# Squares of y on ScalarE in place of VectorE's statistics, in the dense stage of a two-layer graph kernel

## The chip, the cores and the metric

The kernel runs on one core of one Trainium2 chip. The metric is the device time of one execution in microseconds (us), lower is better; the time of a version is the median of several runs.

## The reference, cut to what matters

100,000 nodes with 128 features each pass through two graph layers over 25,000 edges. A node that no edge points to needs no attention and no aggregation, so most of the result is dense work per node. The kernel's dense stage does this for all nodes, as if none had an edge; later stages recompute the nodes that have some. Cut to the layer norm that the change touches:

```python
def layernorm(x, g, b, eps=1e-05):
    mu = jnp.mean(x, axis=-1, keepdims=True)
    var = jnp.var(x, axis=-1, keepdims=True)
    return (x - mu) * jax.lax.rsqrt(var + eps) * g + b
...
beta = jax.nn.sigmoid(jnp.concatenate([he, node_emb, he - node_emb], axis=-1) @ W_beta)
he = beta * node_emb + (1.0 - beta) * he
h = layernorm(he, ln1_g, ln1_b)
out = jax.nn.relu(h @ W_ff1) @ W_ff2
return layernorm(out + he, ones, zeros)        # y = out + he
...
x = x + _L0_gnn_ref(relu(layernorm(x)), ...)
x = x + _L1_gnn_ref(relu(layernorm(x)), ...)   # without edges: x plus a constant row
```

The last layer norm of the first layer needs the variance of y per node. In the kernel y has mean zero by construction (the residual is the normed row, and the second weight matrix is centred, w2_c), so the variance is also the sum of the squares of y divided by 128.

## The kernel before

The kernel has three stages, one after the other: the dense stage over all nodes (which also gathers and prepares the edges), a stage over edges, and a stage that writes the touched nodes. The change lies in the dense stage.

The dense stage takes 1024 nodes at a time (a group, 98 in all): 128 partitions by 8 nodes by 128 features, two nodes interleaved as a pair, so that reading one node has a stride of two. Every engine has a program of its own: a list of pieces, each with a lag. In tick n an engine does each piece in the order of its list, for group n minus the lag. Semaphores between engines hold the order of the data; an engine that waits lets nothing behind it pass. Pieces named EACH run every tick, pieces named SPARSE (the edges) every second one. A tick in which TensorE does the logits (L905), with the ticks of the other engines that go with it, is called even here, the one in which it does the products (L897 to L900) odd. From the fourth round on, the ticks are the body of a loop of eight.

The pieces around the change, by engine, with their lines in the kernel before:
- ScalarE: the roots of x (L821, L823, d_roots), the hidden layer's Relu per half (L856, d_hidden, two of 128x512), the normed rows d_un (L840, d_normed, eight of 128x128), and the roots of y (L864, L866, d_roots_of_y), last in the list. In odd ticks two reciprocals (L807, L810) stand between L840 and L864.
- VectorE: the residual per half, which makes y (L731, d_residual, four of 128x128), the statistics of x (L675) and of the clipped rows v (L686), the statistics of y (L742, d_stats_of_y, four instructions, one for each pair of nodes), in odd ticks the statistics of gathered rows (L187 to L204), and, first in the next tick, the result (L752, d_result, which needs the roots of y).
- TensorE: the transposes of d_un (L925, per half), the down projection (L950, per half, whose half 1 needs that residual half 0 is done) and the up projection (L937, per half); and the logits (L905) in even ticks, which need a product of VectorE (L624).

y lies in d_y, which has two slots, as has d_un. d_un is written by L840, read by the transposes and the residual, and written again two groups later:

```python
act.wait_ge(d_nmt_done, a.done())
after(act, d_y_done[1], a.done(2))
for j in range(TD):
    last = act.activation(d_un[:, s, j], node(d_v[:, s], j), ACT.Identity, bias=..., scale=...)
```

Of the kernel before, what the change touches and what calls it, by code (L numbers as in the profile page):

```python
# [124 lines left out]
def build(nc, x, x_pairs, attrT, fT, w_col, w_row, src_col, dst_col, next_col, src_row, dst_row,  # L125
# [23 lines left out]
    with ctx:  # L149
# [162 lines left out]
        def fsb(name, shape, dt=F32):  # L312
# [3 lines left out]
            for n in sizes.values():  # L316
# [56 lines left out]
        d_out = fsb("d_out", [P, U, TD, D])  # L373
        d_xbn, d_vbn, d_ybn = (fsb("d_" + n, [P, 2, PAIRS * 6]) for n in ("xbn", "vbn", "ybn"))
        (d_lnx, d_rstd, d_dot, d_arg0, d_arg, d_ex, d_exp1, d_beta, d_scale, d_scale2, d_uvar, d_ln, d_rinv, d_t, d_nmt, d_lny,
# [5 lines left out]
         d_exp1_done, d_beta_done, d_scale_done, d_scale2_done, d_uvar_done, d_ln_done, d_rinv_done, d_t_done, d_nmt_done,  # L381
         d_un_done, d_ybn_done, d_lny_done, d_rstdy_done, d_xc_done, d_out_done) = named("d", (
             "xbn_done v_done vbn_done prod_done dot_done arg0_done arg_done lnx_done rstd_done ex_done exp1_done beta_done "
             "scale_done scale2_done uvar_done ln_done rinv_done t_done nmt_done un_done ybn_done lny_done rstdy_done xc_done "
             "out_done"))
# [9 lines left out]
        def node(tile, j):  # L395
            return by_pair(tile)[:, j // 2, :, j % 2]
# [64 lines left out]
        with nc.Block() as block:  # L461
# [102 lines left out]
            def _(dve):  # L564
# [170 lines left out]

                def d_stats_of_y(a):

                    s = a.slot(2)
                    dve.wait_ge(d_y_done[0], a.done())
                    dve.wait_ge(d_y_done[1], a.done())  # L740
                    for q in range(PAIRS):
                        last = dve.bn_stats(d_ybn[:, s, q * 6:(q + 1) * 6], d_y[:, s, q * 2 * D:(q + 1) * 2 * D])  # L742
                    last.then_inc(d_ybn_done, 1)

                def d_result(a):
# [5 lines left out]
                    for j in range(TD):  # L751
# [6 lines left out]
                                   (EACH, 1, d_gates), (EACH, 0, d_stats), (EACH, 3, d_residual(1)), (EACH, 1, d_shift),  # L758
                                   (SPARSE, 7, f_denominators), (SPARSE, 4, f_normed), (EACH, 0, d_clipped), (EACH, 3, d_stats_of_y),
                                   (SPARSE, 3, f_stats)], (1, 5, 2 * T), ROUND)  # L760

            @block.scalar
            def _(act):
# [70 lines left out]
                def d_normed(a):  # L834

                    s = a.slot(2)
                    act.wait_ge(d_nmt_done, a.done())
                    after(act, d_y_done[1], a.done(2))
                    for j in range(TD):
                        last = act.activation(d_un[:, s, j], node(d_v[:, s], j), ACT.Identity, bias=d_nmt[:, s, j:j + 1],  # L840
                                              scale=d_t[:, s, j:j + 1])
                    last.then_inc(d_un_done, 1)
# [8 lines left out]
                def d_hidden(e):  # L851
# [6 lines left out]
                    return step  # L858

                def d_roots_of_y(a):  # L860

                    s = a.slot(2)
                    act.wait_ge(d_ybn_done, a.done())
                    act.activation(d_lny[:, s], stat(d_ybn[:, s], 2), ACT.Ln, scale=1.0 / D, bias=eps_col[:, 0:1]).then_inc(d_lny_done, 1)  # L864
                    act.wait_ge(d_lny_done, a.done())
# [3 lines left out]
                                   (SPARSE, 7, f_exps), (SPARSE, 5, f_relus), (SPARSE, 4, f_roots), (EACH, 2, d_hidden(0)),  # L869
                                   (EACH, 1, d_roots_of_u), (EACH, 2, d_transposed(1)), (EACH, 0, d_roots), (EACH, 2, d_hidden(1)),  # L870
                                   (EACH, 1, d_normed), (SPARSE, 7, f_reciprocals), (EACH, 3, d_roots_of_y)], (1,), ROUND)

# [721 lines left out]
```

## Time and profile before

| what | value |
|---|---|
| runs of before, us | 4256.32, 4270.79, 4270.03 (median 4270.03) |
| profiled execution, us | 4274.86 |
| its span, us | 4273.1 |
| its mean granted TensorE clock | 0.695 of full speed |
| busy over the span: TensorE, VectorE, ScalarE, GpSimd | 68%, 69%, 43%, 50% |

A span is the time from the first to the last instruction. Busy shares are means over all three stages. In the rows below PE is TensorE's matmul, PEld its weight load, DVE VectorE, ACT ScalarE and POOL GpSimd; an L with a number is a line of the kernel before; "room" is the large tile of which the dense stage's tiles are parts, "bank" is PSUM. PEclk is the granted TensorE clock, where 1.00 is 2.4 GHz and 0.50 is 1.2 GHz. "[2.98 <-ACT room L866]" says that the engine stood idle for 2.98 us before the instruction, and that the instruction of L866 on ScalarE ended it; "issue" stands where nothing in the profile explains the idle time.

### The profile page before, as it was taken

How to read it: one execution, taken by the hardware profiler on the slowest of the kernel's cores; microseconds unless marked ns; L12 is line 12 of the kernel's file. 1: busy time of each engine (PE TensorE's matmuls, PEld its weight loads, DVE VectorE, ACT ScalarE, POOL GpSimd, SP SyncE). 2: the span in 40 equal slices, each digit the busy share in tenths (PEclk: the TensorE clock that was granted, in tenths of full speed). 3: DMA queues.
4: the chain of work that ended last, by engine and by line, in shares of the span. 5: the costliest groups of instructions: out<-in, count | busy, mean ns of one | idle time of the engine just before them, and what ended most of it. 6: DMA issues, size and time to landing. Idle time of an engine off the chain costs nothing. (4 is left out here: it accounts for less than half of the span.)

```text
span 4273.1 us, 50478 instructions
## 1 busy us (share of the span) xinstructions
PE 2917.2 (68%) x11374; PEld 1994.6 (47%) x11374; DVE 2931.9 (69%) x9721; ACT 1855.3 (43%) x4708; POOL 2140.6 (50%) x1733
## 2 busy tenths in 40 slices
PE   5677677767666677666766588888888887434343
PEld 3444444444444444444443477666666676222221
DVE  6888887877878787878886687777777874111111
ACT  4444444444444443444443455555555553222222
POOL 4433343433333333333331266666666666788887
PEclk9778777877878787877787566566666655555555
DMA  6422222222222222222220233233332321233333
GB/s 230 181 80 73 85 76 66 72 77 70 71 65 84 65 77 65 82 67 77 64 76 32 71 60 67 56 58 65 60 57 57 68 56 17 29 31 31 31 31 29
DMA packets 232544, 289.51 MB, mean 68 GB/s; under 512 B 119233, under 2 KB 145656, under 8 KB 229158
## 3 DMA queue, kind: packets, MB, share of 16 engines
q1 hardware_dynamic: 147078, 198.64, 15.5%
q0 software_dynamic: 81536, 62.76, 10.2%
q10 hardware_dynamic: 3744, 26.36, 1.6%
q14 instruction: 157, 1.29, 0.1%
q8 instruction: 29, 0.48, 0.0%
HBM read 153.61 MB, written 135.74 MB: 68 GB/s over the span
## 5 line engine op out<-in xcount | busy, mean ns | idle before, releaser
L550 POOL TENSOR_TENSOR room<-room,wb_row 128x1024 f32<-128x1024 f32 x98 | 195.1, 1991 | 1317.8 <-DVE room L683 1317.8
L950 PE MATMUL bank<-w_c,room 128*128 128x128 f32 x3136 | 607.9, 375 | 245.2 <-DVE room L731 245.2
L950 PEld LDWEIGHTS bank<-w_c,room 128*128 128x128 f32 x3136 | 584.7, 287 | 256.3 <-issue 256.3
L937 PE MATMUL bank<-room,w_g 128*128 128x512 f32 x784 | 473.5, 735 | 9.9 <-ACT room L848 9.2
L450 POOL DMA_INDIRECT room<-in_x_dram,room x392 | 410.5, 1047 | 104.4 <-issue 98.5
L856 ACT ACTIVATE room<-bank,z_bias 128x512 f32<-128x512 f32 x392 | 246.0, 678 | 452.0 <-PE bank L937 452.0
L925 PE MATMUL bank<-ident,room 128*128 128x128 f32 x784 | 158.0, 336 | 329.4 <-ACT room L840 329.4
L752 DVE SCALAR_TENSOR_TENSOR room<-room 128x128 f32<-128x128 f32 x784 | 216.6, 348 | 213.3 <-ACT room L866 167.7
L731 DVE SCALAR_TENSOR_TENSOR room<-room,bank 128x128 f32<-128x128 f32 x784 | 219.2, 341 | 181.2 <-PE bank L950 181.2
L1120 POOL DMA_INDIRECT agg<-room x196 | 311.2, 1588 | 61.8 <-issue 56.0
L1142 POOL DMA_INDIRECT out_dram<-room x196 | 307.8, 1571 | 66.9 <-issue 58.9
L1508 PE MATMUL bank<-room 128*128 128x64 f32 (+1 forms) x1568 | 339.8, 388 | 0.0
L925 PEld LDWEIGHTS bank<-ident,room 128*128 128x128 f32 x784 | 105.3, 167 | 484.3 <-ACT room L840 394.3
L840 ACT ACTIVATE room<-room 128x128 f32<-128x128 f32 x784 | 317.3, 493 | 0.0
L1508 PEld LDWEIGHTS bank<-room 128*128 128x128 f32 x1568 | 315.4, 297 | 0.0
L937 PEld LDWEIGHTS bank<-room,w_g 128*128 128x128 f32 x784 | 174.4, 248 | 187.4 <-issue 172.0
L187 DVE BATCH_NORM_STATS2 room<-room 128x6 f32<-128x128 f32 x1176 | 249.0, 277 | 5.0 <-POOL room L1085 1.7
L1290 DVE SCALAR_TENSOR_TENSOR room<-room,ssp_b 128x512 f32<-128x512 f32 x49 | 36.8, 751 | 309.6 <-ACT room L1418 309.6
L815 ACT ACTIVATE room<-room 128x8 f32<-128x8 f32 x98 | 20.5, 210 | 526.6 <-DVE room L700 526.6
L454 POOL DMA_INDIRECT out_dram<-room x196 | 196.6, 1003 | 91.6 <-POOL room L1107 45.9
L557 POOL TENSOR_TENSOR room<-room,c_row 128x1024 f32<-128x1024 f32 x98 | 233.8, 2385 | 0.0
L450 POOL DMA_INDIRECT room<-agg,room x196 | 201.7, 1029 | 62.2 <-issue 60.7
(192 smaller groups left out, 6614.4 us busy)
## 6 DMA issues: line engine op xcount, KB each, us to landing
room<-in_x_pairs_dram SPq DMA_DIRECT2D x98, 512.0 KB, 4.2
out_dram<-room SPq DMA_DIRECT2D x98, 512.0 KB, 4.6
agg<-zeros ACTq DMA_DIRECT2D x25, 1024.0 KB, 7.5
room<-in_dst_row_dram SPq DMA_DIRECT2D x49, 256.5 KB, 4.1
room<-in_attrT_dram SPq DMA_DIRECT2D x49, 256.0 KB
xd_dram<-room SPq DMA_DIRECT2D x49, 256.0 KB, 2.9
q_dram<-room SPq DMA_DIRECT2D x49, 256.0 KB, 3.1
room<-q_dram SPq DMA_DIRECT2D x49, 256.0 KB, 2.7
```

What stands on the lines that cost most here:

```text
L187: last = dve.bn_stats(self.bn[:, s, j], src[:, j])
L450: pool.indirect_dma_start(to, None, dram, bass.IndirectOffsetOnAxis(ap=index, axis=0), bounds_check=last_row, oob_is_err=False).then_inc(s ...
L557: pool.tensor_tensor(d_xc[:, k].rearrange("p (q t d) -> p q t d", q=PAIRS, t=2), by_node(d_x[:, k]), c_b_pairs, ALU.add)\
L731: last = dve.scalar_tensor_tensor(node(d_y[:, s], j), d_un[:, s, j], d_root[:, a.slot(U), j:j + 1], tiles(D_O)[:, j - e * T], ALU.mult, AL ...
L840: last = act.activation(d_un[:, s, j], node(d_v[:, s], j), ACT.Identity, bias=d_nmt[:, s, j:j + 1], scale=d_t[:, s, j:j + 1])
L856: last = act.activation(d_rz[:, e * H2 + h], bank[:, D_Z + h], ACT.Relu, bias=z_bias[:, h:h + 1])
L925: last = pe.transpose(bank[:, D_TR, j * P:(j + 1) * P], d_un[:, s, e * T + j], ident[:])
L937: last = pe.matmul(bank[:, D_Z + h], w1_g[:, h * P:(h + 1) * P], d_unT[:, e], start=True, stop=True)
L950: last = pe.matmul(tiles(D_O)[:, j], d_rz[:, e * H2 + h, j * P:(j + 1) * P], w2_c[:, h], start=(h == 0), stop=(h == H2 - 1))
L1120: pool.indirect_dma_start(agg, bass.IndirectOffsetOnAxis(ap=b_agg_idx[:, k, j:j + 1], axis=0), b_tot[:, s, j], None, bounds_check=AGG_ROWS ...
L1142: pool.indirect_dma_start(out, bass.IndirectOffsetOnAxis(ap=c_lead[:, k, j:j + 1], axis=0), c_res[:, k, j], None, bounds_check=N - 1, oob_ ...
L1508: last = pe.matmul(tots[:, i, 0:w], b_eq[:, s, j * R + i * P:j * R + (i + 1) * P], b_xij[:, s, j, 0:w], start=(j == 0), stop=(j == T - 1))
```

## The change

VectorE's piece d_stats_of_y is taken out, with its tile d_ybn and its semaphore. ScalarE gets two pieces d_squares, one for each half of four nodes: each squares the rows of y into d_un, which nobody reads any more for this group, and writes the sum over the features into d_sumsq. Half 0 stands after the roots of x, half 1 between hidden half 1 and the normed rows. d_normed now waits for the squares of two groups before (they write the same slot of d_un), and the roots of y wait for both squares and read the sums.

```diff
-                def d_stats_of_y(a):
-
-                    s = a.slot(2)
-                    dve.wait_ge(d_y_done[0], a.done())
-                    dve.wait_ge(d_y_done[1], a.done())
-                    for q in range(PAIRS):
-                        last = dve.bn_stats(d_ybn[:, s, q * 6:(q + 1) * 6], d_y[:, s, q * 2 * D:(q + 1) * 2 * D])
-                    last.then_inc(d_ybn_done, 1)
-
...
-                                   (SPARSE, 7, f_denominators), (SPARSE, 4, f_normed), (EACH, 0, d_clipped), (EACH, 3, d_stats_of_y),
+                                   (SPARSE, 7, f_denominators), (SPARSE, 4, f_normed), (EACH, 0, d_clipped),
                                    (SPARSE, 3, f_stats)], (1, 5, 2 * T), ROUND)
...
                     act.wait_ge(d_nmt_done, a.done())
-                    after(act, d_y_done[1], a.done(2))
+                    after(act, d_squares_done[0], a.done(2))
+                    after(act, d_squares_done[1], a.done(2))
...
+                def d_squares(e):
+                    def step(a):
+                        s = a.slot(2)
+                        act.wait_ge(d_y_done[e], a.done())
+                        for j in range(e * T, (e + 1) * T):
+                            last = act.activation(d_un[:, s, j], node(d_y[:, s], j), ACT.Square, accum_out=d_sumsq[:, s, j:j + 1])
+                        last.then_inc(d_squares_done[e], 1)
+                    return step
+
                 def d_roots_of_y(a):
 
                     s = a.slot(2)
-                    act.wait_ge(d_ybn_done, a.done())
-                    act.activation(d_lny[:, s], stat(d_ybn[:, s], 2), ACT.Ln, scale=1.0 / D, bias=eps_col[:, 0:1]).then_inc(d_lny_done, 1)
+                    act.wait_ge(d_squares_done[0], a.done())
+                    act.wait_ge(d_squares_done[1], a.done())
+                    act.activation(d_lny[:, s], d_sumsq[:, s], ACT.Ln, scale=1.0 / D, bias=eps_col[:, 0:1]).then_inc(d_lny_done, 1)
...
-                                   (EACH, 1, d_roots_of_u), (EACH, 2, d_transposed(1)), (EACH, 0, d_roots), (EACH, 2, d_hidden(1)),
-                                   (EACH, 1, d_normed), (SPARSE, 7, f_reciprocals), (EACH, 3, d_roots_of_y)], (1,), ROUND)
+                                   (EACH, 1, d_roots_of_u), (EACH, 2, d_transposed(1)), (EACH, 0, d_roots), (EACH, 3, d_squares(0)), (EACH, 2, d_hidden(1)),
+                                   (EACH, 3, d_squares(1)), (EACH, 1, d_normed), (SPARSE, 7, f_reciprocals), (EACH, 3, d_roots_of_y)], (1,), ROUND)
```

ScalarE in the second half of an even tick, before: the copy of the transposes (L848), the roots of x, hidden half 1, the normed rows, the roots of y.

```order
L848 ACTIVATE room<-bank 128x512
L821 ACTIVATE room<-room,eps_col 128x8
L823 ACTIVATE room<-room 128x8
L856 ACTIVATE room<-bank,z_bias 128x512 x2
L840 ACTIVATE room<-room 128x128 x8
L864 ACTIVATE room<-room,eps_col 128x8
L866 ACTIVATE room<-room 128x8
```

The same place in the changed kernel, where the lines are L842 for the copy, L814 and L816 for the roots of x, L859 for the squares, L850 for hidden half 1, L834 for the normed rows and L868, L870 for the roots of y:

```order
L842 ACTIVATE room<-bank 128x512
L814 ACTIVATE room<-room,eps_col 128x8
L816 ACTIVATE room<-room 128x8
L859 ACTIVATE room<-room 128x128 x4
L850 ACTIVATE room<-bank,z_bias 128x512 x2
L859 ACTIVATE room<-room 128x128 x4
L834 ACTIVATE room<-room 128x128 x8
L868 ACTIVATE room<-room,eps_col 128x8
L870 ACTIVATE room<-room 128x8
```

Four squares came ahead of hidden half 1, and four between it and the normed rows.

VectorE at the end of an odd tick, before: the clipped rows and their statistics (L683, L686), the statistics of y (L742), the statistics of the gathered rows (L187 and its combination), and the result as the first piece of the next tick (L752).

```order
L683 TENSOR_TENSOR room<-room 128x1024
L686 BN_STATS room<-room 128x6 x4
L742 BN_STATS room<-room 128x6 x4
L187 BN_STATS room<-room 128x6 x8
L197 TENSOR_TENSOR room<-room 128x8
L198 TENSOR_TENSOR room<-room 128x8
L200 SCALAR_TENSOR_TENSOR room<-room 128x8
L201 SCALAR_TENSOR_TENSOR room<-room 128x8
L204 SCALAR_TENSOR_TENSOR room<-room 128x8
L752 SCALAR_TENSOR_TENSOR room<-room 128x128 x8
```

The same place in the changed kernel, where L683 is L685, L686 is L688 and L752 is L745:

```order
L685 TENSOR_TENSOR room<-room 128x1024
L688 BN_STATS room<-room 128x6 x4
L187 BN_STATS room<-room 128x6 x8
L197 TENSOR_TENSOR room<-room 128x8
L198 TENSOR_TENSOR room<-room 128x8
L200 SCALAR_TENSOR_TENSOR room<-room 128x8
L201 SCALAR_TENSOR_TENSOR room<-room 128x8
L204 SCALAR_TENSOR_TENSOR room<-room 128x8
L745 SCALAR_TENSOR_TENSOR room<-room 128x128 x8
```

The four statistics of y are gone; everything else on VectorE keeps its order.

## Rows read from the trace of the kernel before

**Rows 1.** Busy time by stretch: dense stage, even tick, turn; columns in the header.

```profile
core 0: us, PE busy (x) PEld busy (x) DVE busy (x) ACT busy (x) POOL busy (x), PEclk, DMA share, GB/s
60.00:2310.00 2250.00, 1566.90 (x5786) 992.07 (x5786) 1828.68 (x5472) 1011.73 (x2537) 810.88 (x571) 0.79 0.25 80
1214.50:1225.50 11.00, 9.80 (x34) 4.17 (x34) 9.63 (x34) 4.07 (x11) 1.69 (x1) 0.87 0.03 11
1265.20:1280.30 15.10, 13.95 (x34) 6.42 (x34) 9.96 (x36) 3.72 (x10) 2.02 (x2) 0.61 0.00 1
```

**Rows 2.** Groups by line, 60 to 2310 us: busy us, mean ns | idle before <-releaser.

```profile
L950 PE MATMUL bank<-w_c,room 128*128 128x128 f32 x3104 | 602.3, 375 | 245.2 <-DVE room L731 245.2
L840 ACT ACTIVATE room<-room 128x128 f32<-128x128 f32 x766 | 310.1, 493 | 0.0
L752 DVE SCALAR_TENSOR_TENSOR room<-room 128x128 f32<-128x128 f32 x777 | 214.7, 349 | 213.3 <-ACT room L866 167.7 <-issue 45.3
L925 PE MATMUL bank<-ident,room 128*128 128x128 f32 x768 | 154.2, 335 | 310.3 <-ACT room L840 310.3
```

**Rows 3.** Timeline of ScalarE, even tick: start us, us, operation, count [idle before].

```profile
1224.38 1.27 ACT L856 ACTIVATE room<-bank,z_bias 128x512 f32<-128x512 f32 x2 [6.03 <-PE bank L937]
1225.54 3.24 ACT L840 ACTIVATE room<-room 128x128 f32<-128x128 f32 x8
...
1229.00 0.21 ACT L866 ACTIVATE room<-room 128x8 f32<-128x8 f32 x1
```

**Rows 4.** Timeline of VectorE where the odd tick begins.

```profile
1229.25 2.19 DVE L752 SCALAR_TENSOR_TENSOR room<-room 128x128 f32<-128x128 f32 x8 [2.98 <-ACT room L866]
```

**Rows 5.** Timeline of TensorE: waits in an even tick and after a turn.

```profile
1207.70 0.66 PE L925 MATMUL bank<-ident,room 128*128 128x128 f32 x4 [1.92 <-ACT room L840]
...
1214.55 1.02 PE L905 MATMUL bank<-room,head_of 128*8 128x512 f32 x2 [0.90 <-DVE room L624]
...
1228.83 1.11 PE L925 MATMUL bank<-ident,room 128*128 128x128 f32 x4 [4.49 <-ACT room L840]
...
1265.18 1.87 PE L905 MATMUL bank<-room,head_of 128*8 128x512 f32 x2 [6.86 <-DVE room L624]
```

**Rows 6.** Timeline of VectorE, odd tick and the loop's turn.

```profile
1240.36 1.11 DVE L731 SCALAR_TENSOR_TENSOR room<-room,bank 128x128 f32<-128x128 f32 x4
...
1245.41 1.12 DVE L731 SCALAR_TENSOR_TENSOR room<-room,bank 128x128 f32<-128x128 f32 x4 [1.70 <-PE bank L950]
...
1259.99 2.19 DVE L752 SCALAR_TENSOR_TENSOR room<-room 128x128 f32<-128x128 f32 x8 [5.69 <-issue]
```

**Rows 7.** Timeline of ScalarE, the same odd tick.

```profile
1247.79 1.27 ACT L856 ACTIVATE room<-bank,z_bias 128x512 f32<-128x512 f32 x2 [2.72 <-PE bank L937]
...
1253.70 0.21 ACT L866 ACTIVATE room<-room 128x8 f32<-128x8 f32 x1
```

**Rows 8.** Timelines of VectorE and ScalarE, ends of two other odd ticks.

```profile
827.73 0.21 ACT L866 ACTIVATE room<-room 128x8 f32<-128x8 f32 x1
...
828.84 0.17 DVE L204 SCALAR_TENSOR_TENSOR room<-room 128x8 f32<-128x8 f32 x1
...
1205.75 1.39 DVE L742 BATCH_NORM_STATS2 room<-room 128x6 f32<-128x256 f32 x4
1207.06 1.63 DVE L187 BATCH_NORM_STATS2 room<-room 128x6 f32<-128x128 f32 x8
...
1209.13 0.21 ACT L866 ACTIVATE room<-room 128x8 f32<-128x8 f32 x1
...
1209.40 0.17 DVE L204 SCALAR_TENSOR_TENSOR room<-room 128x8 f32<-128x8 f32 x1
```

**Rows 9.** Line L752: total us and number of its waits of one kind.

```profile
  issue: 45.3, 9
```

**Rows 10.** Groups by line in the whole run: columns as in rows 2.

```profile
L1418 ACT ACTIVATE room<-room,half_col 128x512 f32<-128x512 f32 x49 | 35.3, 721 | 1.6
L1416 ACT ACTIVATE room<-room 128x512 f32<-128x512 f32 x49 | 30.7, 627 | 0.0
L1171 DVE DVE_READ_ACCUMULATOR room<-room,wb_row 128x1 f32 x196 | 15.0, 77 | 0.0
```

More of the change, by code:

```diff
@@ L373, in build @@
         d_out = fsb("d_out", [P, U, TD, D])
-        d_xbn, d_vbn, d_ybn = (fsb("d_" + n, [P, 2, PAIRS * 6]) for n in ("xbn", "vbn", "ybn"))
+        d_xbn, d_vbn = (fsb("d_" + n, [P, 2, PAIRS * 6]) for n in ("xbn", "vbn"))
+        d_sumsq = fsb("d_sumsq", [P, 2, TD])
+        d_squares_done = ring("d_squares_done", HALVES)
         (d_lnx, d_rstd, d_dot, d_arg0, d_arg, d_ex, d_exp1, d_beta, d_scale, d_scale2, d_uvar, d_ln, d_rinv, d_t, d_nmt, d_lny,
@@ L381, in build @@
          d_exp1_done, d_beta_done, d_scale_done, d_scale2_done, d_uvar_done, d_ln_done, d_rinv_done, d_t_done, d_nmt_done,
-         d_un_done, d_ybn_done, d_lny_done, d_rstdy_done, d_xc_done, d_out_done) = named("d", (
+         d_un_done, d_lny_done, d_rstdy_done, d_xc_done, d_out_done) = named("d", (
              "xbn_done v_done vbn_done prod_done dot_done arg0_done arg_done lnx_done rstd_done ex_done exp1_done beta_done "
-             "scale_done scale2_done uvar_done ln_done rinv_done t_done nmt_done un_done ybn_done lny_done rstdy_done xc_done "
+             "scale_done scale2_done uvar_done ln_done rinv_done t_done nmt_done un_done lny_done rstdy_done xc_done "
              "out_done"))
```

## The prediction

> **What bounds the kernel now.** I read the page's busy row first, then busy time by stage, then the waits grouped by line inside the stage that the diff touches, and last the timeline of ScalarE, VectorE and TensorE over two ticks. The dense stage fills the first 2310 us of the span. VectorE is its busiest engine, 1828.68 us of 2250, against 1566.90 for TensorE and 1011.73 for ScalarE [rows 1]. But 81% is not full, so the reader should look for what ends VectorE's idle time. L752 (the result, first piece of a VectorE tick) waited 167.7 us for ScalarE's L866, the roots of y; L925 (TensorE's transposes) waited 310.3 us for ScalarE's L840; TensorE's down projection L950 waited 245.2 us for VectorE's residual L731 [rows 2]. ScalarE, the least busy of the three, is waited for in two of the three. So the stage is a loop over all three engines, and what counts is which part of each engine's tick lies in the loop.
>
> Ticks alternate, since the sparse pieces run every second tick. At the end of an **even** tick ScalarE does hidden half 1 (L856) at 1224.38, as soon as TensorE's up projection lets it, then eight activations of d_un (L840), then the roots of y (L864, L866), which end at 1229.21 [rows 3]. VectorE had finished its last piece, the statistics of y (L742), and waited 2.98 us for those roots until 1229.25; TensorE waited 4.49 us for L840 [rows 4, 5]. So everything stands behind ScalarE there. In the **odd** tick that follows, VectorE goes from L752 to its residual half 0 at 1240.36, and that releases TensorE's down projection of half 1, the wait of L950 above [rows 2, 6]. Then TensorE works, and ScalarE's hidden half 1, L840 and roots end the tick at 1253.91 [rows 7].
>
> At the end of the odd tick VectorE and ScalarE arrive almost together. In one such place VectorE's last instruction ended at 1209.57 and the roots at 1209.34; in another 829.01 and 827.94 [rows 8]. VectorE is 0.23 to 1.07 us the later. And where the program's loop of eight ticks turns, VectorE idles 5.69 us by "issue" before L752 [rows 6]; L752 has nine such waits in the run [rows 9].
>
> **What goes.** Four BATCH_NORM_STATS2 per tick on VectorE. They take 1.39 us merged, and the next instruction starts 1.31 us after them (1205.75 to 1207.06) [rows 8], so a tick of VectorE shortens by 1.31 us. At the end of an even tick this only lengthens the 2.98 us wait, so it is worth nothing there. At the end of an odd tick VectorE reaches its last instruction 1.31 us earlier, and can use it only until it meets ScalarE.
>
> **What comes.** Eight Square activations of 128x128 per tick on ScalarE, each with a sum, four between d_roots and hidden half 1, four between hidden half 1 and L840.
> The first four lie in idle time: ScalarE waits 6.03 us before hidden half 1 in the even tick and 2.72 us in the odd one, and the residual of half 0 that they need was done before: at 1241.47, where that wait of 2.72 us begins at 1245.07 [rows 3, 6, 7]. Cost nothing; if that cover went, they would cost as much as the second four.
> The second four are not covered: residual half 1 is done well before (1246.53 against L856's end at 1249.06) [rows 6, 7], so they don't wait, but L840 stands behind them, and the roots of y and TensorE's transposes behind L840. No queue of DMAs is behind them in these ticks.
>
> Price of one Square: L840 is of the same shape and reads with the same stride, 493 ns with two column operands (bias and scale); a column costs 721 less 627, 94 ns (L1418 against L1416, alike but for the bias column); Square has none, so 493 - 188 = 305 ns [rows 2, 10]. Eight L840 take 3.24 us [rows 3], so each follows (3.24 - 0.49)/7 = 0.39 us after the other, an overlap of 0.10; Squares would follow at 0.20 us. The sum of a row must also be read out. VectorE does that with an instruction of its own, 77 ns (L1171, READ_ACCUMULATOR) [rows 10]; no trace row shows it on ScalarE. Lower bound 0.08 us, upper bound a small instruction of ScalarE, L866 at 0.21 [rows 3]; I take 0.14, halfway. Four pairs then take 4 x 0.34 = 1.36 us. L840 writes the buffer (d_un) into which the Squares write, and waits for their semaphore, so the overlap of 0.10 is lost and a little more. **S = 1.5 us** per tick; bounds 4 x 0.28 = 1.1 with no such loss, and 4 x (0.305 + 0.21) + 0.1 = 2.2 with no overlap at all.
>
> **Sum.** 98 ticks, 49 of each kind. Every even end pays S: 49 x 1.5 = 73.5. At an odd end without a turn of the loop, ScalarE comes 1.5 later, VectorE was 0.65 later than ScalarE (the middle of 0.23 and 1.07) and its gain is useless: 1.5 - 0.65 = 0.85, times 40 = 34. TensorE there has 1.92 us of waiting ahead of L925 and again 0.90 ahead of L905 [rows 5], where it waits for VectorE, so VectorE's delay is the one that counts. At the nine turns VectorE sets the start alone (1259.99 against roots at 1253.91), and its 1.31 us is a gain: -11.8. Together +96 us. As a formula: 89 S - 38, so 60 at S = 1.1 and 158 at S = 2.2. The sum is made on the profiled execution, 4274.86 us with a span of 4273.1, and gives 4371 for it; the median of the runs, 4270.03, lies 4.8 us under that execution, so the forecast is 4371 - 5 = **4366 us**, from 4330 to 4428 by S alone. The edge stages (2310 us on) hold nothing of the change. The moved offsets of small tiles and the one semaphore more I cost at nothing.
>
> **Rivals.**
> *The clock goes down too.* TensorE's idle time grows by the same time that the ticks grow. In the even tick ahead of L840 it ran from L905 at 1214.55 for 11.0 us, with a granted clock of 0.87 (mostly 2.4 GHz, partly 1.2); after the 6.86 us wait at a turn the same work took 15.1 us at 0.61, mostly at 1.2 GHz [rows 1, 5]. If the longer idle end of the odd tick (1.92 plus 1.5) costs half of that difference in 40 even ticks: 40 x 2.05 = 82 more, **4448 us**. Against it: the work right after that wait has slack before L905, and the wait at L905 itself becomes shorter. The Trainium skill ("TensorE: Matmul & The Clock Gate", What's actually happening) says that the throttled clock is the default and that activity releases it; the row at 0.61 after idle time agrees.
> *Most of it is absorbed.* S at 1.1 gives +60; and at the turns TensorE's wait ahead of L905 shrinks from 6.86 by 1.31 and by the 1.1 that L925 starts later, to about 4.4 us, after which the clock may be higher: 9 x (15.1 - 11.0) = 37 less. **4293 us**, the edge of no change.
> *VectorE is the bound: faster.* If the Squares of half 1 delayed nothing, because L840 or hidden half 1 turned out not to be the last at the tick's end, S is 0 and the formula gives -38: **4232 us**; the point from which it decides is S below 38/89 = 0.43 us, that is 0.11 per Square with its sum. For it: VectorE's 81% and the odd ends, where it was the later. Against: the waits on L866 and L840 in every even tick. The Trainium skill ("Perfetto Trace Analysis", Identifying the Most-Contended Engine) says that the engine with the highest occupancy is the most contended and to be relieved first; by that 98 x 1.31 = 128 us would go, 4142 us. Here its idle time ends on ScalarE, so I give it little.
>
> **Chances.** The sum 0.66, clock 0.15, absorbed 0.12, VectorE bound 0.07. No change means within 0.5%, 21 us, about what a measurement of this kernel can tell. The faster case gives 0.07; half of the absorbed case falls within 21 us, with a little of the clock's play, 0.07; slower 0.86. The range: 4295 leaves out the faster case and a part of the absorbed one, 4440 leaves out the upper half of the clock case, while Squares that don't overlap at all (4428) are inside.
>
> **What would show it.** L742 is gone, and VectorE's waits for the roots of y rise from 167.7 us by 49 x (1.5 + 1.31) = 138 at even ends and 40 x (1.5 + 1.31 - 0.65) = 86 at odd ones, to about 390 us. TensorE's wait for L840 rises from 310.3 by about 98 x 1.5, to some 455 us. ScalarE's wait before hidden half 1 falls by the first Squares' time. Squares stand at 0.30 us each, with a separate readout row, and L840 starts 1.5 us after hidden half 1 ends. The stage from 60 us ends some 96 us later, and the stages behind it take as long as before. A pair of Square and readout above 0.5 us, or below 0.15, would break the size; an L925 that no longer waits for L840, the mechanism; a granted clock of the stage other than 0.79 by more than 0.02, the sum's assumption that TensorE's work keeps its time.

## The result and the profile after

The changed kernel is slower. It takes 4381.24 us (median of 4 runs, 4375.91 to 4392.72) against 4270.41 for the kernel before in the same session: ratio 1.0263, 95% interval 1.0221 to 1.0305, or 111 us more. The forecast was 4366 us, 96 more, with a range of 4295 to 4440. The profiled execution took 4376.34 us, with a span of 4374.6 against 4273.1.

The line numbers have moved. In the changed kernel hidden half 1 is L850 (L856 before), the normed rows L834 (L840), the roots of y L868 and L870 (L864, L866), the Squares L859, the result L745 (L752), the residual L733 (L731), the transposes L929 (L925), the down projection L954 (L950), the up projection L941 (L937) and the logits L909 (L905).

The stretches of the changed kernel, with the columns of [rows 1]: the dense stage, now to 2410 us, everything behind it, and the work that follows one turn of the loop, from the logits to the start of the normed rows.

```profile
core 0: us, PE busy (x) PEld busy (x) DVE busy (x) ACT busy (x) POOL busy (x), PEclk, DMA share, GB/s
60.00:2410.00 2350.00, 1577.64 (x5796) 1003.31 (x5796) 1770.16 (x5091) 1254.86 (x4088) 802.78 (x570) 0.77 0.24 77
2410.00:4374.00 1964.00, 1339.08 (x5508) 1001.20 (x5508) 1062.83 (x4140) 822.87 (x2117) 1302.57 (x1128) 0.58 0.29 48
1318.80:1332.40 13.60, 11.02 (x35) 4.42 (x34) 9.04 (x32) 6.54 (x26) 3.71 (x2) 0.83 0.00 1
```

Most of the loss lies in the dense stage: its last roots of y end 91 us later (2309.74 against 2400.77). From there to the end the profiled execution takes 10.5 us more than the kernel before (1973.8 against 1963.4), though the change leaves the program there as it was. These 10.5 us come bit by bit in the edge stage: the changed kernel is 91 us behind where that stage begins, and 101 where it ends (3647 us in the kernel before). With the same eight Squares e3 takes 1963.7 us for this part and f2 1966.4, e1 1976.8, so the 10.5 us are not shown to belong to the change. VectorE's busy time in the dense stage fell by 58 us, from the 1828.68 of [rows 1]. ScalarE's rose by 243, from 1011.73. The kernel got longer all the same, because the waits grew. The groups by line of the changed kernel from 60 to 2410 us, columns as in [rows 2]:

```profile
L954 PE MATMUL bank<-w_c,room 128*128 128x128 f32 x3104 | 595.6, 372 | 249.6 <-DVE room L733 249.6
L834 ACT ACTIVATE room<-room 128x128 f32<-128x128 f32 x765 | 309.9, 488 | 10.9
L859 ACT ACTIVATE room<-room 128x128 f32<-128x128 f32 x776 | 234.4, 308 | 8.6 <-DVE room L733 8.6
L859 ACT ACTIVATION_READ_ACCUMULATOR room<-room 128x1 f32 x776 | 148.2, 191 | 0.0
L745 DVE SCALAR_TENSOR_TENSOR room<-room 128x128 f32<-128x128 f32 x784 | 216.2, 348 | 385.8 <-ACT room L870 341.2 <-issue 44.6
L929 PE MATMUL bank<-ident,room 128*128 128x128 f32 x768 | 165.9, 354 | 446.8 <-ACT room L834 446.8
```

Compare with [rows 2]: VectorE's wait for the roots of y doubled, from 167.7 to 341.2 us, and TensorE's wait for the normed rows grew from 310.3 to 446.8. Both end on ScalarE. The wait of the down projection for VectorE's residual, the one that the lighter VectorE might have shortened, stayed (245.2 before, 249.6 now).

What ScalarE does between hidden half 1 and the normed rows stands in its timeline, odd tick, columns as in [rows 3]:

```profile
1253.00 1.27 ACT L850 ACTIVATE room<-bank,z_bias 128x512 f32<-128x512 f32 x2 [1.48 <-PE bank L941]
1254.16 0.31 ACT L859 ACTIVATE room<-room 128x128 f32<-128x128 f32 x1
1254.37 0.20 ACT L859 ACTIVATION_READ_ACCUMULATOR room<-room 128x1 f32 x1
1254.46 0.31 ACT L859 ACTIVATE room<-room 128x128 f32<-128x128 f32 x1
...
1255.07 0.31 ACT L859 ACTIVATE room<-room 128x128 f32<-128x128 f32 x1
1255.28 0.19 ACT L859 ACTIVATION_READ_ACCUMULATOR room<-room 128x1 f32 x1
1255.58 3.24 ACT L834 ACTIVATE room<-room 128x128 f32<-128x128 f32 x8
```

From the start of hidden half 1 to the start of the normed rows is now 2.58 us. It was 1.16 (1224.38 to 1225.54 in [rows 3]), so the step in between costs S = 1.42 us. A pair of Square and readout takes 0.30 us from start to start: the readout is recorded with 0.19, but the next Square starts 0.09 to 0.10 after it.

To see where the loss of the dense stage arises, take the end of each roots of y as the end of a tick and measure from one end to the next (means of ticks 9 to 95, from the two ScalarE timelines):

| interval that ends with | number | before, us | after, us | change, each | change, all |
|---|---|---|---|---|---|
| an even tick, no turn of the loop in it | 35 | 20.93 | 21.80 | +0.87 | +30.5 |
| an odd tick | 43 | 24.39 | 26.16 | +1.78 | +76.5 |
| an even tick, with a turn of the loop in it | 8 | 31.00 | 27.71 | -3.3 | -26.3 |
| the even tick eight after the last turn | 1 | 23.13 | 20.38 | -2.8 | -2.8 |

The loop turns eight times: of the nine waits in [rows 9], eight are 5.4 to 5.8 us long, and the ninth, at 500 us, is 0.21. With 13 us from the ticks ahead of these, the table's sum is the 91 us of the dense stage. An even and an odd interval belong together, since a delay at the odd end lengthens the odd interval and shortens the next. A pair without a turn costs 0.87 + 1.78 = 2.65 us more. A pair with one gains: -3.3 + 1.78 = -1.5.

At the turn the loss of the odd end is won back. Two things that can do it stand in the timelines of the changed kernel's TensorE, ScalarE and VectorE at one turn (columns as in [rows 3]):

```profile
1315.05 3.78 PE L941 MATMUL bank<-room,w_g 128*128 128x512 f32 x4 [3.35 <-ACT room L842]
1318.77 1.62 PE L909 MATMUL bank<-room,head_of 128*8 128x512 f32 x2
...
1308.53 0.21 ACT L870 ACTIVATE room<-room 128x8 f32<-128x8 f32 x1
1313.42 0.60 ACT L789 ACTIVATE room<-bank 128x512 f32<-128x512 f32 x1 [4.68 <-issue]
...
1313.58 2.19 DVE L745 SCALAR_TENSOR_TENSOR room<-room 128x128 f32<-128x128 f32 x8 [5.46 <-issue]
```

First, VectorE stalls at the turn as it did (5.46 us, 5.69 in [rows 6]). The roots end at 1308.74, and VectorE starts 4.84 us later, where it was 6.08 (1253.91 to 1259.99 in [rows 6, 7]); so 1.24 of what ScalarE lost was free there. Second, ScalarE now stalls as well, 4.68 us ahead of L789, and this holds TensorE's up projection back to where TensorE used to idle: 3.35 us of waiting before the up projection, and none before the logits, where [rows 5] have 6.86. The stretch from the logits to the normed rows then ran at a granted clock of 0.83 in 13.60 us, of which 1.42 are the Squares. In [rows 1] it took 15.1 at 0.61, so the old work in it gained 2.9 us.

### The profile page after: what moved, and what is told of

Its sections match the earlier page's. It is cut to its first block and busy times, and to the rows that moved or that the text cites. A ratio compares the mean times of both kernels' runs of the same rounds, so it can differ in the third digit from the quotient of the medians.

```text
span 4374.6 us, 51654 instructions
## 1 busy us (share of the span) xinstructions
PE 2937.0 (67%) x11374; PEld 2017.5 (46%) x11374; DVE 2865.6 (66%) x9329; ACT 2101.0 (48%) x6276; POOL 2135.9 (49%) x1733
## 5 line engine op out<-in xcount | busy, mean ns | idle before, releaser
L954 PE MATMUL bank<-w_c,room 128*128 128x128 f32 x3136 | 601.2, 372 | 249.6 <-DVE room L733 249.6
L954 PEld LDWEIGHTS bank<-w_c,room 128*128 128x128 f32 x3136 | 582.5, 286 | 261.6 <-issue 261.6
L941 PE MATMUL bank<-room,w_g 128*128 128x512 f32 x784 | 487.8, 754 | 35.5 <-ACT room L842 35.2
L929 PE MATMUL bank<-ident,room 128*128 128x128 f32 x784 | 169.7, 355 | 465.9 <-ACT room L834 465.9
L745 DVE SCALAR_TENSOR_TENSOR room<-room 128x128 f32<-128x128 f32 x784 | 216.2, 348 | 385.8 <-ACT room L870 341.2
L850 ACT ACTIVATE room<-bank,z_bias 128x512 f32<-128x512 f32 x392 | 246.2, 678 | 339.2 <-PE bank L941 339.2
L929 PEld LDWEIGHTS bank<-ident,room 128*128 128x128 f32 x784 | 112.9, 177 | 610.6 <-ACT room L834 514.9
L1512 PE MATMUL bank<-room 128*128 128x64 f32 (+1 forms) x1568 | 352.5, 399 | 0.0
L1512 PEld LDWEIGHTS bank<-room 128*128 128x128 f32 x1568 | 328.2, 308 | 0.0
L733 DVE SCALAR_TENSOR_TENSOR room<-room,bank 128x128 f32<-128x128 f32 x784 | 219.2, 341 | 160.7 <-PE bank L954 160.7
L834 ACT ACTIVATE room<-room 128x128 f32<-128x128 f32 x784 | 317.6, 488 | 11.0
L941 PEld LDWEIGHTS bank<-room,w_g 128*128 128x128 f32 x784 | 178.3, 253 | 218.5 <-issue 179.1
L187 DVE BATCH_NORM_STATS2 room<-room 128x6 f32<-128x128 f32 x1176 | 249.6, 277 | 7.8 <-issue 2.8
L859 ACT ACTIVATE room<-room 128x128 f32<-128x128 f32 x784 | 236.8, 308 | 8.6 <-DVE room L733 8.6
```

The costliest lines, as they stand in the source:

```text
L187: last = dve.bn_stats(self.bn[:, s, j], src[:, j])
L850: last = act.activation(d_rz[:, e * H2 + h], bank[:, D_Z + h], ACT.Relu, bias=z_bias[:, h:h + 1])
L859: last = act.activation(d_un[:, s, j], node(d_y[:, s], j), ACT.Square, accum_out=d_sumsq[:, s, j:j + 1])
L929: last = pe.transpose(bank[:, D_TR, j * P:(j + 1) * P], d_un[:, s, e * T + j], ident[:])
L941: last = pe.matmul(bank[:, D_Z + h], w1_g[:, h * P:(h + 1) * P], d_unT[:, e], start=True, stop=True)
L954: last = pe.matmul(tiles(D_O)[:, j], d_rz[:, e * H2 + h, j * P:(j + 1) * P], w2_c[:, h], start=(h == 0), stop=(h == H2 - 1))
```

## Experiments

All of them use the medians of several runs, with the kernel before run beside them. In three batches the kernel before took 4274.0 us (e1 to e4), 4272.28 (f1 to f4) and 4269.85 (g1 to g4). The theory at the outset: the second four Squares delay everything behind them by S at each tick's end, and the statistics taken from VectorE give a little back. The rival: other costs (the clock, readouts, a wait that nobody costed) carry the loss.

### e1: both halves' Squares ahead of hidden half 1

```diff
-  (EACH, 3, d_squares(0)), (EACH, 2, d_hidden(1)), (EACH, 3, d_squares(1)), (EACH, 1, d_normed), ...
+  (EACH, 3, d_squares(0)), (EACH, 3, d_squares(1)), (EACH, 2, d_hidden(1)), (EACH, 1, d_normed), ...
```

> Same work as the changed kernel, but the second four Squares stand ahead of hidden half 1, beside the first four, and no longer between it and the normed rows. Theory (what costs is the 1.42 us that ScalarE's second Squares put into the tick's last chain): the delay goes; 89 S - 38 with S near 0.1 to 0.2 (the odd tick leaves 1.48 us of wait for 1.2 us of Squares) gives 4270 - 20 to - 30 us, 4240 to 4255. Rival (any extra work on ScalarE costs, wherever it stands, 240 us of busy time in all): still near 4380. Rival (the loop's turn, where ScalarE now idles 4.68 us by issue, is what costs): also near 4380, as the body has as many instructions.

Measured: 4304.84 us, ratio 1.0049 (1.0022 to 1.0077). That is 76 us less than the changed kernel, so the place of the second Squares was most of the loss. TensorE's wait for the normed rows fell back near its old value, and the normed rows start right behind hidden half 1 again:

```profile
L929 PE MATMUL bank<-ident,room 128*128 128x128 f32 x768 | 162.1, 348 | 327.8 <-ACT room L834 327.8
```

```profile
1263.77 0.32 ACT L859 ACTIVATE room<-room 128x128 f32<-128x128 f32 x1 [0.30 <-DVE room L733]
...
1264.99 1.24 ACT L850 ACTIVATE room<-bank,z_bias 128x512 f32<-128x512 f32 x2
1266.13 3.25 ACT L834 ACTIVATE room<-room 128x128 f32<-128x128 f32 x8
```

But the kernel did not come out below the kernel before, as it had to if VectorE's 1.31 us per odd end were worth something. It stayed 31 us above.

### e2: VectorE's statistics dropped, and nothing in their place

```diff
-  (EACH, 0, d_clipped), (EACH, 3, d_stats_of_y), (SPARSE, 3, f_stats)
+  (EACH, 0, d_clipped), (SPARSE, 3, f_stats)
...
-  act.wait_ge(d_ybn_done, a.done())
-  act.activation(d_lny[:, s], stat(d_ybn[:, s], 2), ACT.Ln, ...)
+  act.wait_ge(d_y_done[1], a.done())
+  act.activation(d_lny[:, s], stat(d_vbn[:, s], 2), ACT.Ln, ...)
```

The roots are taken of the statistics of v, so the variance of y is not computed.

> The kernel before without VectorE's statistics of y and without any Squares; the roots of y read the statistics of v instead, so the variance of y is left out of the computation. Theory: VectorE's 128 us of busy time (98 times 1.31) are worth only what the odd ends and the turns give: 40 x 0.65 + 9 x 1.31 = 38 us, up to 55 with what the clock gives back at the turns (-3.2 us each were seen): 4215 to 4235 us. Rival (VectorE bounds the dense stage by its occupancy): 4270 - 128 = 4142 us.

Measured: 4304.2 us, ratio 1.0064 (1.0047 to 1.0082). Taking 98 times 1.31 = 128 us of work off the busiest engine, and adding none, made the kernel 30 us slower. Both expectations fell. Where VectorE's time at the odd ends went is one instruction, L197, the first step of combining the statistics of the gathered rows (128x8, a few words per lane). From 700 to 2200 us, by line, first the kernel before, then the changed kernel, then e2:

```profile
L197 DVE TENSOR_TENSOR room<-room 128x8 f32<-128x8 f32 x31 | 10.3, 332 | 1.1
L197 DVE TENSOR_TENSOR room<-room 128x8 f32<-128x8 f32 x31 | 50.4, 1626 | 1.1
L197 DVE TENSOR_TENSOR room<-room 128x8 f32<-128x8 f32 x31 | 50.9, 1642 | 1.1
```

Without the statistics of y in front of it L197 takes 1.31 us longer, just what they took. The timelines of VectorE and GpSimd in e2 say why:

```profile
1363.20 1.63 DVE L187 BATCH_NORM_STATS2 room<-room 128x6 f32<-128x128 f32 x8
1364.87 1.64 DVE L197 TENSOR_TENSOR room<-room 128x8 f32<-128x8 f32 x1
1366.42 0.16 DVE L198 TENSOR_TENSOR room<-room 128x8 f32<-128x8 f32 x1
...
1362.12 2.00 POOL L550 TENSOR_TENSOR room<-room,wb_row 128x1024 f32<-128x1024 f32 x1 [15.15 <-DVE room L683]
1364.08 2.39 POOL L557 TENSOR_TENSOR room<-room,c_row 128x1024 f32<-128x1024 f32 x1
```

GpSimd's sum L557 ends at 1366.47 and L197 at 1366.51: L197 does not end before L557 does. L198, an operation of the same kind and size on the same tensor, takes 0.16 us right after. In the kernel before the same instruction also ends with the sum, but had been reached late:

```profile
1206.63 2.39 POOL L557 TENSOR_TENSOR room<-room,c_row 128x1024 f32<-128x1024 f32 x1
...
1208.72 0.33 DVE L197 TENSOR_TENSOR room<-room 128x8 f32<-128x8 f32 x1
```

Both end at 1209.02 to 1209.05. GpSimd's two instructions start when VectorE's L683 ends, and last 4.4 us; the statistics of v, of y and of the gathered rows on VectorE fill just about that time. So the statistics of y stood where VectorE would otherwise wait for GpSimd.

The Trainium skill ("SBUF — State Buffer", Who interferes with whom) says that a VectorE instruction with two SBUF inputs contends with a GpSimd instruction that reads SBUF, and (SBUF: two separate sides) that whichever starts first holds the shared port pair for its whole length while the other is fully blocked. The trace agrees: 1.64 us beside the sum, 0.16 us behind it.

### e3: the Squares added, VectorE's statistics kept

```diff
-  (SPARSE, 7, f_denominators), (SPARSE, 4, f_normed), (EACH, 0, d_clipped),
+  (SPARSE, 7, f_denominators), (SPARSE, 4, f_normed), (EACH, 0, d_clipped), (EACH, 3, d_stats_of_y),
```

The roots read the statistics as before; the Squares' sums are computed and not used.

> The changed kernel with VectorE's statistics of y put back and used, the Squares computed for nothing: ScalarE's part of the change alone. Theory: even ends 49 x 1.42 = 70, odd ends 40 x (1.42 - 0.67 x share) about 30, turns 0 in place of a gain: 4270 + 100 to + 130, 4370 to 4400, that is 10 to 40 us above the changed kernel. Rival (VectorE is the bound as well, so its 1.31 us per tick come on top): 4381 + 128 = 4510 us.

Measured: 4371.27 us, ratio 1.0224 (1.0203 to 1.0245), 97 us over the kernel before. That lies at the lower end of the expected time, but not above the changed kernel: with VectorE's statistics kept, the kernel is no slower than without them (the 10 us by which it is faster are not clear, as the intervals of the two ratios overlap). L197 is back at 326 ns. So the Squares alone carry the loss, and the removal on VectorE gave nothing back.

### e4: only the first four Squares

```diff
-  (EACH, 2, d_hidden(1)), (EACH, 3, d_squares(1)), (EACH, 1, d_normed), ...
+  (EACH, 2, d_hidden(1)), (EACH, 1, d_normed), ...
```

The statistics of y are gone as in the changed kernel, and the roots read the statistics of v, so half of the sum is missing and the other half unused.

> The changed kernel without the second four Squares; the roots of y read the statistics of v, so the variance of y is left out. Theory (the first four lie in ScalarE's idle time and cost nothing): as without any Squares, 4215 to 4240 us. Rival (each Square costs by its place in ScalarE's order, the first as much as the second): half of the loss, about 4325 us. For the loop's turn: ScalarE's wait by issue there, 0.36 us before and 4.68 after, should be between them if the size of the body sets it.

Measured: 4283.95 us, ratio 1.0032 (1.0006 to 1.0057). The number expected was missed, since it counted VectorE's gain, but the four Squares in front of hidden half 1 are nearly free: 10 us above the kernel before (3 to 24 by the interval), 20 below e2, which has none, though the intervals of these two overlap. TensorE's wait for the normed rows is 310.2 us, as in [rows 2].

### f1, f2, f3: TensorE kept busy

Useless matmuls (128 rows by 256 columns, a result that nothing reads) stand ahead of TensorE's waits, in the kernel before (f1), the changed kernel (f2) and e1 (f3). If the loss, or e1's remainder, came through a lower TensorE clock, it should vanish.

```diff
+  def keep(n):
+      def step(a):
+          for _ in range(n):
+              pe.matmul(bank[32:64, L_, 0:2 * P], ident[:, 0:32], w1_g[:, 0:2 * P], start=True, stop=True)
+      return step
...
-  (EACH, 2, d_transposes(1)), (EACH, 3, d_down(1)), (SPARSE, 8, f_spreads), (EACH, 2, d_up(1)), (SPARSE, 5, f_products)
+  (EACH, 2, d_transposes(1)), (SPARSE, 5, keep(8)), (EACH, 3, d_down(1)), (SPARSE, 8, f_spreads), (EACH, 2, d_up(1)),
+  (SPARSE, 5, f_products), (SPARSE, 6, keep(6)), (SPARSE, 5, keep(2))
```

> The kernel before with matmuls of no use on TensorE in its waits (6 of 128x256 at the end of an even tick, 2 at the end of an odd one, 8 ahead of the down projection of half 1 in an odd tick), written to partitions of a PSUM bank that nobody reads. Theory (what an even tick takes after L905, 13.9 to 17.2 us in before and 18.6 to 22.1 at a turn, is set by the granted clock after TensorE's idle time): the clock of the stage rises from 0.79, the ticks come near their shortest, up to 40 x 1.5 + 9 x 4.9 + 43 x 0.8 = 138 us less, half of it likely: 4140 to 4220 us. Rival (the matmuls only stand in the way, the clock does not follow them): 4274 or slower.

Measured: 4269.56 us, ratio 1.0001 (0.9974 to 1.0028). The granted clock of the dense stage rose from 0.79 [rows 1] to 0.91, and no time came of it:

```profile
60.00:2260.00 2200.00, 1731.29 (x7210) 943.48 (x7210) 1808.80 (x5406) 1003.60 (x2519) 803.54 (x571) 0.91 0.25 81
```

> The changed kernel with the same matmuls. Theory: ScalarE's 1.42 us stays on the path whatever the clock is: 49 x 1.42 + 40 x 0.75 = 100 us more than the kernel before with these matmuls. Rival (a good part of the change's cost is the clock that longer idle ends lose): under 60 us more than it.

Measured: 4374.68 us, ratio 1.0248 (1.0204 to 1.0291), with a stage clock of 0.89. Against f1 that is 105 us, as much as without the matmuls. The change's cost does not run through the clock.

> The kernel with all eight Squares ahead of hidden half 1, with the same matmuls. Theory (its 31 us over the kernel before are the clock's phase, not ScalarE or VectorE): within 10 us of the kernel before with these matmuls, above or below. Rival (the Squares still delay hidden half 1, or ScalarE's turn of the loop does): 30 us more than it.

Measured: 4250.24 us, ratio 0.9972 (0.9945 to 1.0000), where e1 was 31 us over the kernel before. It lies 19 us under f1, more than the expected 10, but their intervals overlap. The granted clock of its stage is 0.92, e1's 0.78. Since e1 and f3 differ in TensorE's matmuls only, what kept e1 up is not work on ScalarE or VectorE by itself. How it comes about stays open (below).

### f4: e2 without GpSimd's sum

```diff
-  pool.tensor_tensor(d_xc[:, k].rearrange(...), by_node(d_x[:, k]), c_b_pairs, ALU.add).then_inc(d_xc_done, 1)
+  pool.memset(d_xc[:, k, 0:1], 0.0).then_inc(d_xc_done, 1)
```

In the loop the sum is left out and one column written in its place, so the result misses that term.

> The kernel without statistics of y and without Squares, and in the loop also without GpSimd's sum of x and the constant row (L557, a write of one column in its place): the variance of y and that sum are left out. Theory (VectorE's L197, a tensor_tensor with two inputs in SBUF, waits until GpSimd's L557 ends, and that ate the 1.31 us that VectorE gained at the end of odd ticks: L197 takes 1.32 us there in place of 0.27): L197 takes 0.17 us, VectorE ends the odd tick 1.2 us earlier. Rival (the long L197 waits for the statistics ahead of it on VectorE itself): L197 still above 1 us.

Measured: 4252.97 us, ratio 0.9954 (0.9932 to 0.9977), 51 us less than e2. Between 700 and 2200 us L197 takes 219 ns in the mean. One place in VectorE's timeline:

```profile
999.88 1.43 DVE L187 BATCH_NORM_STATS2 room<-room 128x6 f32<-128x128 f32 x7
1001.35 0.17 DVE L197 TENSOR_TENSOR room<-room 128x8 f32<-128x8 f32 x1
```

So GpSimd's sum is what held L197, as an intervention and not only by the times at which they end.

### g1 to g4: GpSimd's sum moved away

The same sum, but later in GpSimd's program: behind the gathers, which now come earlier, and held until VectorE has reached the variance of u (d_uvar, a step of VectorE's next tick). Applied to the kernel before (g1), e1 (g2), the changed kernel (g3), and g2 with 6, 5 and 2 useless matmuls in the places where f1 has 8, 6 and 2 (g4).

```diff
+  held(pool, pool_passed, d_uvar_done, ...)
   pool.tensor_tensor(d_xc[:, k].rearrange(...), by_node(d_x[:, k]), c_b_pairs, ALU.add).then_inc(d_xc_done, 1)
...
-  walk(pool, GROUPS, [(EACH, 2, d_base), (SPARSE, 1, f_gathers((0, 1, 2, 3))), (SPARSE, 2, f_gathers((4, 5, 6, 7))), (EACH, 0, d_products)], ...)
+  walk(pool, GROUPS, [(SPARSE, 1, f_gathers((0, 1, 2, 3))), (SPARSE, 2, f_gathers((4, 5, 6, 7))), (EACH, 2, d_base), (EACH, 0, d_products)], ...)
```

> The kernel before with GpSimd's sum of x and the constant row (L557) no longer right behind its products, but later in the tick, held until VectorE's small gate products are done (d_uvar, L715). Theory (L557 holds VectorE's L197 at odd ends until it ends; with the statistics of y in front of it that is only 0.17 us of the 0.33): little, 0 to 15 us less than before, 4257 to 4272.

Measured: 4245.9 us, ratio 0.9944 (0.9924 to 0.9965), 24 us less. Here L197 had little to win (0.33 us). Much of the gain stands at the turn, where VectorE's stall by issue fell from the 45.3 us of [rows 9] to 24.7 (in a profiled execution that, at 4221.36 us, lies 25 below the median):

```profile
L753 DVE SCALAR_TENSOR_TENSOR room<-room 128x128 f32<-128x128 f32 x784 | 214.7, 347 | 177.9 <-ACT room L867 153.1 <-issue 24.7
```

> All eight Squares ahead of hidden half 1, and GpSimd's sum moved in the same way. Theory: L197 at odd ends falls from 1.64 to 0.17 us, so VectorE keeps its 1.31 us there; 40 x 0.65 + 9 x 1.31 = 38 us less than the kernel before with the sum moved, 4220 to 4240 us, clock phase of 20 us aside. Rival (something else takes VectorE's gain as well, ScalarE's 4 us at the turns above all): no less than that kernel.

Measured: 4222.82 us, ratio 0.9888 (0.9870 to 0.9905): 47 us below the kernel before, 82 below e1 and 23 below g1. No other kernel of this study has a lower median. Its VectorE at an odd end, and GpSimd's sum, now far behind it:

```profile
1235.29 0.17 DVE L197 TENSOR_TENSOR room<-room 128x8 f32<-128x8 f32 x1
...
1246.38 2.40 POOL L560 TENSOR_TENSOR room<-room,c_row 128x1024 f32<-128x1024 f32 x1 [6.76 <-DVE room L718]
```

The 23 us between g1 and g2 are what taking the statistics off VectorE is worth when neither cost is there: no Square behind hidden half 1, no block on L197. The experiment f4, without Squares and without the sum, lies 19 us under the kernel before, which agrees.

> The changed kernel with GpSimd's sum moved in the same way. Theory (ScalarE's 1.42 us sets all ends; VectorE's gain is used at the nine turns alone): 0 to 15 us less than the changed kernel, 4365 to 4380 us. Rival (GpSimd's hold on L197 is a good part of the change's loss): 4340 or less.

Measured: 4345.35 us, ratio 1.0171 (1.0155 to 1.0188), 36 us less than the changed kernel, between the two expectations, and 99 more than g1. VectorE now arrives early, and waits for ScalarE instead:

```profile
L746 DVE SCALAR_TENSOR_TENSOR room<-room 128x128 f32<-128x128 f32 x784 | 214.9, 347 | 415.9 <-ACT room L871 406.4 <-issue 9.5
```

The wait for the roots of y rose from 341.2 to 406.4 us, so the 1.3 us that L197 no longer takes went largely into it. The stall by issue fell by 35 us (44.6 to 9.5), about the time gained; that it is the same time was not tested.

> All eight Squares early, GpSimd's sum moved, and matmuls of no use in TensorE's waits, fewer than in the runs before (5, 2 and 6 of 128x256). Theory (the early Squares gained 20 us over the kernel before when both had such matmuls): 15 to 25 us less than without them, 4200 to 4220 us, the fastest of all. Rival (the matmuls now stand in the way, as the waits are shorter): slower than without them.

Measured: 4227.99 us, ratio 0.9900 (0.9875 to 0.9925), the same as g2. The gain expected of the clock did not come, as in f1.

### The loss, measured four ways

| pair | difference, us | what differs |
|---|---|---|
| changed kernel less kernel before | +111 | the change |
| e3 less kernel before | +97 | Squares alone, VectorE's statistics kept |
| f2 less f1 | +105 | the change, TensorE kept busy |
| g3 less g1 | +99 | the change, GpSimd's sum out of the way |

## Why the prediction was right, and where it was not

**The mechanism and its size.** The prediction put the loss on the second four Squares, which stand between hidden half 1 and the normed rows, at S = 1.5 us per tick. The trace has 1.42, and moving those four alone took 76 us away (e1). Its parts were off in opposite ways: the four pairs of Square and readout take 4 x 0.30 = 1.20 us, not 1.36, and what the normed rows wait beyond that is 0.22, not 0.14. The Square itself has 308 ns against 305. TensorE's wait for the normed rows came out as 446.8 us (455 forecast), VectorE's for the roots as 341.2 (about 390); the 49 us missing are near the 40 x 1.31 = 52 by which VectorE should have been early at the odd ends, and was not.

**The first four Squares cost next to nothing.** They lie in ScalarE's wait before hidden half 1, which fell from 439.1 us in the kernel before (60 to 2410 us) to 329.1, where 98 times four pairs of 0.30 make 118:

```profile
L856 ACT ACTIVATE room<-bank,z_bias 128x512 f32<-128x512 f32 x384 | 240.9, 677 | 439.1 <-PE bank L937 439.1
...
L850 ACT ACTIVATE room<-bank,z_bias 128x512 f32<-128x512 f32 x384 | 241.1, 678 | 329.1 <-PE bank L941 329.1
```

The experiment e4, which has them alone, lies 10 us above the kernel before, with an interval of 0.06% to 0.57%.

**The step that failed** is the gain: "At the end of an odd tick VectorE reaches its last instruction 1.31 us earlier", and with it "at the nine turns VectorE sets the start alone ... and its 1.31 us is a gain: -11.8". VectorE reached L197 earlier, but L197 then waited for GpSimd's sum, and the last instruction ended where it had ended before. Here is the changed kernel's VectorE at a turn, and GpSimd beside it; the sum ends at 1307.56, L197 at 1307.60:

```profile
1305.97 1.63 DVE L197 TENSOR_TENSOR room<-room 128x8 f32<-128x8 f32 x1
...
1305.18 2.38 POOL L559 TENSOR_TENSOR room<-room,c_row 128x1024 f32<-128x1024 f32 x1
```

The mistake could have been seen. In the kernel before, L197 takes 0.33 us where L198, of the same kind and size, has 0.16, and ends within 0.03 us of GpSimd's L557. The prediction read what VectorE waits for by semaphore, and this wait has none: it appears as a longer instruction.

**The sum came near through errors that offset each other.** Forecast for a pair of ticks without a turn: 1.5 + 0.85 = 2.35 us; measured 2.65, so 40 pairs cost 12 us more. Of the odd end's 0.85 the term "VectorE later than ScalarE by 0.65" was taken from two places, but it holds: over the 35 odd ends without a turn behind them, VectorE's last instruction ended 0.68 us after the roots in the mean. In the changed kernel it ends 1.15 us before them. So the roots came 1.83 us later against VectorE's end, where the Squares' 1.42 was to be expected; between f1 and f2, with TensorE kept busy, the same shift is 1.30. What adds the 0.41 stays open. Forecast for a pair with a turn: 1.5 - 1.31 = +0.19 us; measured -1.5, so the eight turns (the prediction counted nine, as [rows 9] has nine waits) cost 14 us less. That gain at the turns is not VectorE's: the rival "mostly absorbed" described what came (a shorter wait before the logits, a higher clock behind it, 37 us). It happened, at some 23 us if each turn gains the 2.9 of the one shown, but not by the steps that the rival gave: the wait moved to the up projection, behind ScalarE's stall, and the rest was lost in full. That the 12 and the 14 nearly cancel is luck. The forecast as a whole, +96, stands beside 91 us in the dense stage of the profiled executions, 111 between the medians, and 97 to 105 in the other three pairs.

**The rivals.** *The clock goes down too* (4448 us) fell: f2 against f1 shows the same loss with both kernels at 0.89 to 0.91. The stage's granted clock moved from 0.79 to 0.77, just the 0.02 that the prediction had set as its limit. *Mostly absorbed* (4293) fell as a total, as above. *VectorE the bound* (4232) fell, and with it the 4142 us that followed from relieving the busiest engine: e2 relieved it of all 128 us and took 4304. The Trainium skill ("Perfetto Trace Analysis", Identifying the Most-Contended Engine) has the engine with the highest occupancy as the most contended and the first to relieve; the measured 4304 decides against that here. Part of that was held back by GpSimd, but even with both obstacles gone the same 128 us were worth 23 (g2 against g1), less than the 38 that the prediction's formula gives for S = 0.

**What stays open.** Why e1 and e2 lie 31 and 30 us above the kernel before: the block on L197 explains why VectorE's gain is missing, not a loss. In the profiled executions 17 us of it stand in the dense stage of each (last roots at 2326.5 and 2326.8, against 2309.7); e1 has another 13 behind it, where its work is that of the kernel before. In both, one even tick without a turn takes 26.0 us, where none in the kernel before takes more than 22.3 among the 35 of the table. With TensorE kept busy (f3) or the sum moved (g2) the loss is gone, though g2 has five such long ticks. TensorE's clock at the moment of the long stretches is a guess; f1, where a higher clock gained nothing, speaks against a simple form of it. Also open are the 10.5 us behind the dense stage, and what sets the stall by issue at the turn, on VectorE and on ScalarE.

## What to carry to other kernels

Here, work moved to a less busy engine cost its full length (1.42 us a tick) where that engine is the last link of the loop, and next to nothing a few instructions earlier in its program. So look at which wait of another engine ends on it, and put the new work where the engine has to wait itself, ahead of the instruction that the other one waits for. Before counting time taken off an engine as a gain, look at what runs on its neighbours in the time it would arrive: here a small VectorE instruction that read two SBUF operands was held by GpSimd, and the saving turned into time only with GpSimd's sum out of the way (4222.82 us with both moves). This wait had no semaphore; it showed as an instruction that is longer than its twin next to it.

## What the runs showed of the hardware

- A VectorE tensor_tensor of 128x8 with both inputs in SBUF took 1.64 us beside GpSimd's 128x1024 sum, ending with it, and 0.17 us without it.
- A sum taken along by a ScalarE activation of 128x128 shows as a readout of its own with 191 ns in the trace, but takes only 0.09 to 0.10 us of the engine's time when another such activation follows; the pair costs 0.30 us.
- At the loop's turn ScalarE, with the Squares in its program, waited by issue for 4.53 to 5.43 us ahead of its next activation, against 0.36 to 0.39 before. Over the stage that line waited 43.2 us by issue, 39.2 of them at the eight turns, against 5.9 before. In e4, with half of the Squares, it is 35.0; in e1, with all of them in another place, 27.4. The longer stall came with the Squares (e2, without them, has 5.9 again), but not in proportion to them. By line, 60 to 2450 us, the kernel before and then the changed one:

```profile
L796 ACT ACTIVATE room<-bank 128x512 f32<-128x512 f32 x49 | 28.8, 588 | 8.0 <-issue 5.9 <-PE bank L900 2.0
...
L789 ACT ACTIVATE room<-bank 128x512 f32<-128x512 f32 x49 | 28.7, 586 | 45.1 <-issue 43.2 <-PE bank L904 1.7
```

- Raising the granted TensorE clock of a stage from 0.79 to 0.91 by useless matmuls gained no time (f1: 1.0001 of the kernel before), nor did it in g4 against g2 (0.91 and 0.81). In f3 against e1 (0.92 and 0.78) the same matmuls went along with 54 us less; why is open.
